# First layer: order of the routing work, residuals on VectorE, early roots of the first norm

## What was changed

The routing of a block moves one pair nearer to its softmax: turn_x2 and its copy go from the even round of pair 2c+4 to the odd round of 2c+3, the logits to the end of that round, take, route and count to the even round after it, ranks to the end of that even round, spot_ranks, weigh and find_places to the odd round 2c+5, and the scatters begin in that round. The logits are copied as they are; the norm's factor multiplies the gap of the two best (scale_gap) instead of all logits. The residuals go from GpSimd to VectorE, right behind divide. The first norm's statistics and roots get a buffer for each block and are made in five early rounds (EARLY). The loops end two rounds earlier (three on TensorE).

```diff
     psP, psO, psX = k.bank[4:6], k.bank[6], k.bank[7]
+    EARLY = {-4: (0,), -2: (1,), -1: (2, 3), 1: (4, 5), 2: (6, 7)}
...
+        each = lambda name, shape: [sb(f"{name}{c}", shape) for c in range(QUADS)]
-        stats, mom, root_in, rstd, nmr = (two(x, s) for x, s in (
+        stats, mom, root_in, rstd, nmr = (each(x, s) for x, s in (
# GpSimd
...
             for p in range(-4, 2 * QUADS + 6):
                 c = p // 2
-                if 0 <= p - 2 < PAIRS:
-                    residual(p - 2)
+                for q in EARLY.get(p, ()):
+                    root1(q)
                 if p % 2 == 0:
-                    for t in range((c - 3) * BATCH, (c - 3) * BATCH + 2):
+                    for t in range((c - 3) * BATCH + 2, (c - 3) * BATCH + 4):
                         if 0 <= t < TILES:
                             dispatch(t)
-                    if 0 <= c + 2 < QUADS:
-                        root1(c + 2)
                 else:
                     if 0 <= c + 2 < QUADS:
                         bias_values(c + 2)
-                    for t in range((c - 3) * BATCH + 2, (c - 3) * BATCH + 4):
+                    for t in range((c - 2) * BATCH, (c - 2) * BATCH + 2):
                         if 0 <= t < TILES:
                             dispatch(t)
# TensorE
             def project_k(c):
-                if c >= 4:
-                    pe.wait_ge(spotted, c - 3)
+                if c >= 3:
+                    pe.wait_ge(taken, c - 2)
             def project_v(c):
                 if c >= 3:
-                    pe.wait_ge(taken, c - 2)
+                    pe.wait_ge(spotted, c - 2)
             def turn_x2(c):
-                pe.wait_ge(risen, min(8 * (c + 2) + 3, 4 * PAIRS))
+                pe.wait_ge(risen, min(4 * (2 * c + 3) + 1, 4 * PAIRS))
             def route_logits(c):
-                if c + 3 < QUADS:
-                    pe.wait_ge(q_out, c + 4)
+                if c + 2 < QUADS:
+                    pe.wait_ge(v_out, c + 3)
             def route_ranks(c):
                 if c + 3 < QUADS:
-                    pe.wait_ge(v_out, c + 4)
+                    pe.wait_ge(q_out, c + 4)
             def turn(p, gp, w):
-                    elif c >= 2:
-                        pe.wait_ge(copied2, c - 1)
+                if gp == 1 and w == 0 and p % 2 and p >= 3:
+                    pe.wait_ge(copied2, p // 2)
-            for p in range(-3, 2 * QUADS + 6):
+            for p in range(-3, 2 * QUADS + 3):
                 if ahead:
                     score(p + 1, 0)
-                if even and 0 <= c - 3 < QUADS:
-                    route_ranks(c - 3)
                 if behind:
                     mixing(p - 1)
                 if even and 0 <= c + 1 < QUADS:
                     project_k(c + 1)
-                if not even and 0 <= c - 2 < QUADS:
-                    route_logits(c - 2)
...
                 if behind:
                     flip(p - 1)
+                if not even and 0 <= c - 1 < QUADS:
+                    turn_x2(c - 1)
...
                 if even and 0 <= c - 2 < QUADS:
-                    turn_x2(c - 2)
+                    route_ranks(c - 2)
                 if not even and 0 <= c + 2 < QUADS:
                     turn_x(c + 2)
+                if not even and 0 <= c - 1 < QUADS:
+                    route_logits(c - 1)
# VectorE
+            def residual(p):
+                dve.wait_ge(based, p // 2 + 1)
+                dve.wait_ge(divided, p + 1)
+                tile = k.stream[:, 2 * p:2 * p + 2, 0:D]
+                nc.vector.tensor_tensor(tile, mix[p % 2][:, :, :], tile, ALU.add).then_inc(summed, 1)
             def take(c):
                 dve.wait_ge(logits, c + 1)
+                nc.vector.tensor_copy(logit[:, :, :], psX[:, 0:BATCH * EXPERTS].rearrange("p (t e) -> p t e", e=EXPERTS))\
+                    .then_inc(taken, 1)
+            def scale_gap(c):
+                u = c % 2
                 dve.wait_ge(rooted2, c + 1)
-                scale = k.stream[:, c * BATCH:(c + 1) * BATCH, D + 4:D + 5]
-                nc.vector.tensor_tensor(logit[:, :, :], psX[:, 0:BATCH * EXPERTS].rearrange("p (t e) -> p t e", e=EXPERTS),
-                                        scale.to_broadcast([P, BATCH, EXPERTS]), ALU.mult).then_inc(taken, 1)
+                dve.wait_ge(gap, c + 1)
+                nc.vector.tensor_tensor(less[u][:, :], less[u][:, :], k.stream[:, c * BATCH:(c + 1) * BATCH, D + 4], ALU.mult)\
+                    .then_inc(gap_scaled, 1)
-            for p in range(-4, 2 * QUADS + 6):
+            for p in range(-4, 2 * QUADS + 4):
                 if 0 <= p - 2 < PAIRS:
                     divide(p - 2)
-                if even and 0 <= c - 3 < QUADS:
-                    spot_ranks(c - 3)
+                    residual(p - 2)
+                if not even and 0 <= c - 2 < QUADS:
+                    scale_gap(c - 2)
                 if here:
                     peak(p, 1)
                     shift(p, 1)
-                if even and 0 <= c - 3 < QUADS:
-                    weigh(c - 3)
-                    find_places(c - 3)
-                if even and 0 <= c + 2 < QUADS:
-                    measure1(c + 2)
                 if not even and 0 <= c - 2 < QUADS:
+                    spot_ranks(c - 2)
+                    weigh(c - 2)
+                    find_places(c - 2)
+                if even and 0 <= c - 2 < QUADS:
                     take(c - 2)
                     route(c - 2)
                     count(c - 2)
+                for q in EARLY.get(p, ()):
+                    measure1(q)
                 if not even and 0 <= c - 1 < QUADS:
                     measure2(c - 1)
# ScalarE
             def rise_gap(c):
-                act.wait_ge(gap, c + 1)
+                act.wait_ge(gap_scaled, c + 1)
-            for p in range(-4, 2 * QUADS + 6):
+            for p in range(-4, 2 * QUADS + 4):
+                if not even and 0 <= c - 2 < QUADS:
+                    rise_gap(c - 2)
                 if not even and 0 <= c + 2 < QUADS:
                     normalise1(c + 2)
-                if even and 0 <= c - 3 < QUADS:
-                    rise_gap(c - 3)
...
                 if here:
                     rise_up(p, 0, 0)
                     rise_up(p, 0, 1)
+                if not even and 0 <= c - 1 < QUADS:
+                    out_x2T(c - 1)
...
-                if even and 0 <= c - 2 < QUADS:
-                    out_x2T(c - 2)
```

More of the change, by code:

```diff
@@ L350, in first_layer @@
         "indexed", "hot", "picked", "seen", "ranked", "spotted", "placed")
-    (staged0, staged1, staged2, staged3, weights_high, weights_low, wd_loaded, sent, kept, tails, totals, table_sem, gap, risen2, cleared,
+    (staged0, staged1, staged2, staged3, weights_high, weights_low, wd_loaded, sent, kept, tails, totals, table_sem, gap, gap_scaled, risen2, cleared,
      o_cleared, weighed) = counted(
         k, tag, "staged0", "staged1", "staged2", "staged3", "weights_high", "weights_low", "wd_loaded", "sent", "kept", "tails", "totals", "table",
-        "gap", "risen2", "cleared", "o_cleared", "weighed")
+        "gap", "gap_scaled", "risen2", "cleared", "o_cleared", "weighed")
     staged = (staged0, staged1, staged2, staged3)
@@ L432, in root1 @@
             def root1(c):
-                u = c % 2
                 pool.wait_ge(moments, c + 1)
-                nc.gpsimd.tensor_scalar(root_in[u][:, 0, :], mom[u][:, :, 1], EPS, None, ALU.add)
-                nc.gpsimd.tensor_scalar(root_in[u][:, 1, :], mom[u][:, :, 0], -1.0, None, ALU.mult).then_inc(part_rooted, 1)
+                nc.gpsimd.tensor_scalar(root_in[c][:, 0, :], mom[c][:, :, 1], EPS, None, ALU.add)
+                nc.gpsimd.tensor_scalar(root_in[c][:, 1, :], mom[c][:, :, 0], -1.0, None, ALU.mult).then_inc(part_rooted, 1)
                 pool.wait_ge(part_rooted, 2 * c + 1)
-                if c >= 2:
-                    pool.wait_ge(normed, c - 1)
-                nc.gpsimd.tensor_tensor(rstd[u][:, :], root_in[u][:, 0, :], k.const[:, C_ROOT:C_TOKEN].to_broadcast([P, BATCH]),
+                nc.gpsimd.tensor_tensor(rstd[c][:, :], root_in[c][:, 0, :], k.const[:, C_ROOT:C_TOKEN].to_broadcast([P, BATCH]),
                                         ALU.pow).then_inc(part_rooted, 1)
                 pool.wait_ge(part_rooted, 2 * c + 2)
-                nc.gpsimd.tensor_tensor(nmr[u][:, :], root_in[u][:, 1, :], rstd[u][:, :], ALU.mult).then_inc(rooted, 1)
+                nc.gpsimd.tensor_tensor(nmr[c][:, :], root_in[c][:, 1, :], rstd[c][:, :], ALU.mult).then_inc(rooted, 1)
             def root2(c):
@@ L461, in bias_values @@
                     .then_inc(based, 1)
[L463 to L467, removed]
             def weight_low(s):
@@ L683, in measure1 @@
             def measure1(c):
-                u = c % 2
                 for t in range(BATCH):
-                    last = nc.vector.bn_stats(stats[u][:, t, :], k.stream[:, c * BATCH + t, 0:D])
```

(7 more changed lines are left out.)

## The program it belongs to

```python
x = x + _L0_attn_a_ref(_layernorm(x, axis=-1), ...)   # attention in blocks of 64 tokens, 16 heads of 8
x = x + _L0_ffn_ref(_layernorm(x, axis=-1), ...)      # logits = x @ Wr, top 2 of 8, softmax over the two, gated experts
x = x + _L0_attn_b_ref(_layernorm(x, axis=-1), ...)   # attention with a toroidal bias
x = x + _L0_ffn_ref(_layernorm(x, axis=-1), ...)
```

## Baseline

| | |
|---|---|
| time, median of 3 runs | 874.08 us (872.87 to 875.25) |
| the profiled execution | 876.46 us, span 874.2 us |
| busy: TensorE, VectorE, ScalarE, GpSimd | 718.2, 504.5, 480.3, 364.8 us |
| mean granted TensorE clock, as a share of the full one | 0.915 |

### Its profile

How to read it: one execution, slowest core, us unless ns; L and a number is a source line. 1 busy time by engine, 2 the same in 40 slices (tenths; PEclk the granted TensorE clock), 3 DMA queues, 4 the chain that set the end, 5 groups by cost and what they waited for, 6 DMA issues and landing times. The chain is left out here.

```text
span 874.2 us, 26995 instructions
## 1 busy us (share of the span) xinstructions
PE 718.2 (82%) x8818; PEld 582.6 (67%) x8819; DVE 504.5 (58%) x1787; ACT 480.3 (55%) x968; POOL 364.8 (42%) x446
## 2 busy tenths in 40 slices
PE   1589889861699999999788899985189999999960
PEld 1256666650488888888635688874068888888850
DVE  3387887763255555565446567665335555555534
ACT  0588766530466666666326877741056666666620
POOL 1365777577133333333341115667703333333330
PEclk9999999975799999999977999997589999999995
DMA  6144011112111111111143001111211111111117
GB/s 192 40 130 115 27 48 43 39 58 81 38 48 49 46 46 49 49 46 46 34 164 127 3 5 32 39 47 46 73 36 49 46 49 49 47 46 49 46 53 260
DMA packets 53546, 54.45 MB, mean 62 GB/s; under 512 B 8192, under 2 KB 43008, under 8 KB 53472
## 3 DMA queue, kind: packets, MB, share of 16 engines
q1 hardware_dynamic: 41024, 31.61, 12.8%
q0 software_dynamic: 8640, 18.11, 6.3%
q10 hardware_dynamic: 3808, 3.70, 1.3%
HBM read 29.51 MB, written 23.86 MB: 61 GB/s over the span
## 5 line engine op out<-in xcount | busy, mean ns | idle before, releaser
L1641 POOL DMA_INDIRECT expert_out<-moe_b_out,moe_b_place x71 | 68.2, 960 | 145.6 <-DVE moe_b_out L1797 145.6
L1641 POOL DMA_INDIRECT expert_out<-moe_a_out,moe_a_place x71 | 68.2, 960 | 144.9 <-DVE moe_a_out L1797 144.9
L1673 PE MATMUL wide<-wgu,moe_b_hi 128*128 x284 | 94.9, 415 | 0.0
L1673 PE MATMUL wide<-wgu,moe_a_hi 128*128 x284 | 94.3, 413 | 0.2 <-DVE moe_a_lo L1769 0.2
L1062 POOL DMA_INDIRECT routed<-stream,lb_place x64 | 62.6, 977 | 39.3 <-issue 15.7
L1689 PE MATMUL wide<-wd,moe_b_hidT 128*128 x568 | 75.4, 276 | 1.6 <-issue 0.9
L1689 PE MATMUL wide<-wd,moe_a_hidT 128*128 x568 | 75.3, 276 | 1.4 <-DVE moe_a_out L1797 0.7
L479 POOL DMA_INDIRECT routed<-stream,la_place x64 | 63.0, 985 | 29.1 <-issue 16.9
L1689 PEld LDWEIGHTS wide<-wd,moe_b_hidT 128*128 128x128 f32 x568 | 69.0, 192 | 2.5 <-issue 2.5
L1689 PEld LDWEIGHTS wide<-wd,moe_a_hidT 128*128 128x128 f32 x568 | 69.0, 192 | 2.0 <-issue 2.0
L1748 ACT ACTIVATE moe_a_glow<-wide 128x512 f32<-128x512 f32 x71 | 42.5, 599 | 43.8 <-PE wide L1673 43.8
(11 more groups left out here) (280 smaller groups left out, 1683.6 us busy)
## 6 DMA issues: line engine op xcount, KB each, us to landing
moe_a_rows<-routed SPq DMA_DIRECT2D x71, 67.0 KB
moe_b_rows<-routed SPq DMA_DIRECT2D x71, 67.0 KB
lb_outs<-expert_out SPq DMA_DIRECT2D x8, 512.0 KB
la_stage<-in_wg SPq DMA_DIRECT2D x8, 256.0 KB, 2.6
la_stage<-in_wu SPq DMA_DIRECT2D x8, 256.0 KB, 3.1
wd<-in_wd SPq DMA_DIRECT2D x8, 256.0 KB, 3.6
kept<-stream SPq DMA_DIRECT2D x8, 256.0 KB, 2.7
lb_kept<-kept SPq DMA_DIRECT2D x8, 256.0 KB
```

What stands on the lines that cost most here:

```text
L1641: pool.indirect_dma_start(d.expert[:, :], bass.IndirectOffsetOnAxis(ap=place[s % 4][:, 0:1], axis=0), out[u][:, :], None).then_inc(stored[ ...
L1673: last = nc.tensor.matmul(ps[u][:, :], x[u][:, :], w(j, part), start=i == 0, stop=i == 2)
```

## Forecast, written ahead of the run

The first layer's body was taken as bound by TensorE and VectorE waiting on each other in fixed orders, its end by GpSimd's serial scatters. Gains of about 5 us and 4 us make 9 us: 865 us, range 857 to 873.

## Timing with the edit

Faster: a run takes 0.99% less time than it did.

The kernel takes 864.29 us (median of 15 runs, 859.72 to 871.38) where the kernel before, run beside it, takes 875.01 us (15 runs, 867.87 to 884.73). The ratio is 0.9901, 95% interval 0.9878 to 0.9924: about 1% faster, 8.7 us by the ratio and 10.7 us by the medians. The forecast was 865 us.

What follows compares the result with a forecast made beforehand.

Steps and rivals of the forecast that it cites:

- The end of the layer: First layer's drain on GpSimd: 24 serial scatters start from earlier sixth-block places, two residuals leave GpSimd; gain 4 us.
- The body: First layer's rounds, where TensorE and VectorE wait for each other: gain about 5 us.
- half of VectorE's wait for the logits: VectorE idles 14.8 us over seven blocks before scaling the logits; this mostly goes, half counted as time, 7 us.
- a new wait of the key projection: On TensorE, the key projection needs the copied logits, which come after the pair's second shift; charged 2 us.
- The sum: Whole kernel: body about 5 us and end of the layer 4 us, together 9 us, giving 865 us.
- The residuals and the early roots "even": On VectorE: residuals add 6.8 us; against it the first norm's statistics of six blocks leave loaded rounds; called even.
- The strongest way to the other side: First layer: key projections waiting for the take and ScalarE before the gap's exponential lose about 12 us: 880 us; slower 0.10.

## Review

### Why the prediction was right

**The main cause is the place of the routing steps.** With the routing moved, and residuals and roots left as they had been, the kernel took 865.33 us, 0.9878 of the kernel before (interval 0.9806 to 0.9949). With the residuals and the roots moved and the old routing it took 0.9959 (0.9924 to 0.9994). Every kernel with the moved routing lies at 0.9855 to 0.9901, every one with the old at 0.9959 or above; the widest intervals overlap, but the traces part cleanly in two numbers: the time from the last maximum to the last scatter (36.7 to 38.0 us moved, 40.2 to 42.6 us old) and TensorE's idle time from 50 us to the last maximum (9.8 to 10.8 us moved, 13.8 to 14.1 us old).

**The end of the layer: forecast 4 us, measured 5.7 us.** The forecast took the 24 scatters of the last three blocks from the sixth block's places on, let these come about 3 us sooner against the last softmax pair, and took two residuals out of the line. Serial scatters on GpSimd as the end of the layer, and a gain from their earlier release, are right. From the last maximum to the last scatter it fell from 42.5 to 36.8 us (two traces each). Of these 5.7 us the routing alone gives 4.5 us (it measures 38.0 us), and the residuals off GpSimd the last 1.2 us. The places came 4.0 us sooner and not 3: they begin 7.2 us behind the last maximum's start in the three traces with the old routing and residuals on GpSimd, and 3.2 us in all six with the new. But the release was misread. Before the change it was not the sixth block's places that GpSimd waited for, but the fifth's:

```profile
175.72 0.21 DVE L784 TENSOR_REDUCE la_place<-la_spot 128x8 uint32<-128x64 f32 x1
176.22 1.09 POOL L479 DMA_INDIRECT routed<-stream,la_place  x1 [3.61 <-DVE la_place L784]
...
185.81 0.96 POOL L479 DMA_INDIRECT routed<-stream,la_place  x1 [0.30 <-issue]
```

From 176.22 us GpSimd worked without a pause: the fifth block's eight scatters, two residuals and a chain of roots, and only at 189.60 us the sixth block's first scatter, whose places had been there since 186.35 us. In the other three traces with the old routing the unbroken stretch begins with the fifth block's scatters too, at 173.05 to 176.93 us. So by these traces sooner places of the sixth block alone would have moved nothing. What gained is that the fifth block's routing moved forward too: after the change its last scatter was over at 174.18 us, GpSimd stood idle for 4.4 us, and the sixth block's places released it at once. The first of the 24 scatters starts 3.7 us behind the last maximum and not 10.6 us; from the first to the last it takes 33.1 us and not 31.9 us, with one more chain of roots among them and one residual less. The forecast's sum, 3 us for the places and the rest for two residuals, did not have what held the line, and came near in part by luck.

**The body: forecast 5 us, measured 3.7 us.** The forecast counted half of VectorE's wait for the logits as time, 7 us, and took 2 us off for a new wait of the key projection for the copied logits. The wait did go: between 80 and 182 us VectorE had stood idle for the logits and for the ranks 16.6 us, after the change 1.3 us. The last maximum began 3.7 us sooner, between the means of two traces of each kernel; these repeat to within 0.7 and 1.4 us. The step that failed is the price, in both terms. The key projection's new wait is not in the trace; its idle time is 0.7 us, for the tokens' copy, and the query projection waited 6.2 us both times. And half of VectorE's wait is not what the body gained: TensorE is the busier engine, 115 of 129 us before against VectorE's 103 us, and the gain is in its idle time. Busy time of TensorE, its weight loads, VectorE, ScalarE and GpSimd from 50 us to the last maximum, before and after:

```profile
50.00:178.96 128.96, 114.83 (x1930) 80.84 (x1918) 102.62 (x291) 87.90 (x165) 83.12 (x110) 0.96 0.22 65
```

```profile
50.00:174.92 124.92, 115.14 (x1985) 83.07 (x1972) 112.23 (x312) 88.71 (x167) 78.72 (x98) 0.96 0.22 66
```

TensorE is busy for the same 115 us, and its idle time falls from 14.1 to 9.8 us; the body of these two traces is 4.0 us shorter. Two of its waits went, that of the routing's transposes for ScalarE's exponential and that of the scores for VectorE's shift (in total, times, longest):

```profile
PE wide L546 <- ACT la_probT L882: 2.8, 6, 0.5
PE wide L587 <- DVE la_prob L717: 2.2, 3, 1.1
```

After the change the list for the same stretch has neither, and one new wait of 0.4 us; in a second trace of the same kernel the wait for the shift is there with 0.9 us. So of the 7 us that the forecast gave to VectorE's wait, 2.2 us were time that TensorE lost to VectorE; the 2.8 us of the transposes the forecast did not name. VectorE's freed time went into its own work: from 20 us to the last maximum its idle time fell by 15.5 us, while its busy time grew by 11.5 us, from 116.8 to 128.3 us, with 7.2 us of residuals and the choice of experts for a sixth block. That VectorE does not set the body shows in the kernel with the routing alone moved: its VectorE had 8.4 us less work there than that of the whole change, and its last maximum, at 174.69 us, came only 0.2 us sooner. That TensorE's two waits are the body's gain is read from ten traces; no run took away one of them alone.

**The sum, 9 us forecast and 9.4 us in the layer, is better than its parts.** The body was 1.3 us too high and the end 1.7 us too low, and the two cancelled. The kernel as a whole gained 8.7 us by the ratio and 10.7 us by the medians.

**The residuals and the early roots "even".** In sum that holds: with routing moved alone the last scatter came at 212.73 us, with all of the change at 211.74 and 212.99 us. The residual's size was right, 0.427 us in the median for 0.43 forecast. In sum it is 8.1 us and not 6.8 us, because two of the sixteen took 0.74 and 1.33 us beside work of GpSimd; in a second trace of the same kernel it is 11.9 us, with single ones of 1.52, 1.56 and 3.13 us. On the tail the residuals' leaving GpSimd saves 1.2 us. The early roots alone gave 1.0006 of the time before. The Trainium skill, GPSIMD Engine Reference, section 4.1, puts GpSimd at about half of VectorE's speed for operations of two inputs; here the same residual took 0.684 us there and 0.427 us on VectorE, a factor of 1.6, and here the measurement decides.

**The strongest way to the other side**, 880 us by key projections that wait for the take and by ScalarE standing before the gap's exponential, did not happen: between 20 and 182 us the kernel after shows neither wait, and its second trace only ScalarE's, twice, 1.2 us in all. ScalarE's long waits for the scaled gap, 3.0 and 11.4 us, come in the drain, where GpSimd's scatters set the end.

**What stays open.** With the residuals put back on GpSimd the kernel took 862.08 us, ratio 0.9855 (0.9781 to 0.9928), against 0.9901 for the whole change; its body ended 5.0 us sooner, in an execution with TensorE's granted clock at 1.00 and not 0.96 from 88 to 175 us and with nearly the same idle time of TensorE, 9.9 and 9.8 us. So that trace shows the clock and not the residuals; whether the residuals should go back, and whether their place has to do with the clock, is not settled by it.

### What to carry to other kernels

When the end of a stage is one engine's serial work, follow its unbroken stretch back to the item that released it, and check that the engine was idle when that item came: here it was the fifth block's places and not the sixth's. The distance from the last main step to the end repeated to 0.1 us between executions whose absolute marks differed by 0.7 to 1.4 us. Price a wait by what the busiest engine loses to it: here VectorE's waits for logits and ranks fell from 16.6 to 1.3 us, and TensorE, the busiest, stood idle 4 us less. Of a change in several parts, run each part alone: here the main part carried the gain by itself, within an interval of 0.7% to either side, and the parts that came with it gave 0.4% without it.

### What was not expected of the hardware

The unchanged second layer differs more from one execution to the next than the layer that was changed. From its first to its last norm it took 85.4 us in the kernel after, 91.8 us in a second execution of the same kernel and 94.9 us in the kernel with the first norm's roots put back into their old rounds; the first and last start of that group in the first and the last of these traces:

```profile
L1490 ACT ACTIVATE lb_norm<-stream,lb_nmr,lb_rstd x32: 478/494/504, 440.2 to 525.6; 128x128 f32<-128x128 f32 x32
```

```profile
L1490 ACT ACTIVATE lb_norm<-stream,lb_nmr,lb_rstd x32: 477/495/504, 443.7 to 538.6; 128x128 f32<-128x128 f32 x32
```

TensorE's granted clock in these stretches was 1.00, 0.91 and 0.89, and its busy time 73.9, 81.3 and 82.1 us: its busy time grew by 7.4 and 8.2 us where the stretch grew by 6.4 and 9.5 us, at a lower clock. A difference of spans between two traced executions, 16.3 us here, therefore says little; marks inside the changed stage have to be compared.

A residual on VectorE that started 0.22 us into a subtraction on GpSimd took 1.33 us in place of 0.43 us (the row of GpSimd holds two operations):

```profile
70.83 2.68 POOL L465 TENSOR_TENSOR wgu<-la_stage,wgu 128x512 fp32r<-128x512 f32 x2
71.05 1.33 DVE L724 TENSOR_TENSOR stream<-la_mix,stream 128x256 f32<-128x256 f32 x1
```

GpSimd's two operations are 1.3 us each, so the residual ended about 0.2 us after the first of them had ended. In the second execution one started 0.33 us ahead of such a pair, while a scatter of GpSimd still ran, took 3.13 us and ended 0.29 us after the pair:

```profile
101.59 3.13 DVE L724 TENSOR_TENSOR stream<-la_mix,stream 128x256 f32<-128x256 f32 x1
...
101.92 2.51 POOL L465 TENSOR_TENSOR wgu<-la_stage,wgu 128x512 fp32r<-128x512 f32 x2
```

In the two traces of the kernel after this happened to six of 32 residuals (0.56 to 3.13 us), and each ended 0.2 to 0.3 us after an operation of GpSimd. This agrees with the Trainium skill, SBUF — State Buffer, section "SBUF: two separate sides", by which a VectorE operation with two SBUF inputs and a GpSimd operation that reads SBUF hold a shared pair of ports in turn, each for its whole length. Which of the two goes first cannot be read from these start times: in the last two rows the residual started first and ended last.
